# Two attentions: turned maxima and outputs in another place of the order, and the causal mask of query tiles 4 to 7 added by VectorE

## What was changed

Four things. In the second attention `turn` goes to the end of its entry of the row instead of the second place; in the first, `out` goes to the second place instead of the end. In the first attention a turning that is next in order is issued ahead of `weigh`. In the second, scores wider than 512 keys get no mask products: VectorE replaces the reduction by one operation that adds a bf16 table and takes the maximum. GpSimd makes this table, ahead of its other preparations.

```diff
--- before.py
+++ after.py
@@ -63,7 +63,7 @@
 AHEAD = 2
 LN_EPS, RMS_EPS = 1e-5, 1e-6
 MOD_SCALE = 0.1
-MASKED = -1e30
+MASKED, LOWEST = -1e30, -3e38
 
 
 class Program:
@@ -575,6 +575,8 @@
 
         qs, ks = ([first, sb(n, shape, F32R)] for n, first, shape in (("q", p.qs[0], Q_SHAPE), ("k", p.ks[0], K_SHAPE)))
         probs = [sb(f"p{j}", [P, GH, CH]) for j in range(2)]
+        tri = sb("tri", [P, S], BF16) if causal else None
+        tri_made = sem("tri_made") if causal else None
         row_max, neg_max, o_sb, rden, o_out = p.row_max, p.neg_max, p.o_sb, p.rden, p.o_out
         ring = [p.ps(f"a{layer}_ring{j}", [P, 2, CH], ctx) for j in range(2)]
         s_ps = [p.ps(f"a{layer}_s{j}", [P, CH], ctx) for j in range(3)]
@@ -651,9 +653,9 @@
                     here.append(("max", *units[u]))
                     u += 1
                 if i == 0 and g >= 0 and turned[0] < GROUPS:
-                    here.insert(1, ("turn", *turned))
+                    here.insert(len(here) if causal else 1, ("turn", *turned))
                 if i == 1 and done_before[0] >= 0:
-                    here.append(("out", *done_before))
+                    here.insert(len(here) if causal else 1, ("out", *done_before))
                 out.append(here)
             assert u == len(units)
             return out
@@ -734,6 +736,11 @@
         def _(pool):
             before.buffers(pool)
             clear_rows(p, qs[1], ks[1], rows_clear)
+            if causal:
+                nc.gpsimd.memset(tri[:], 0.0).then_inc(tri_made, 1)
+                pool.wait_ge(tri_made, 1)
+                nc.gpsimd.affine_select(out=tri[:, S - P:S], in_=tri[:, S - P:S], compare_op=ALU.is_ge, fill=MASKED, base=0,
+                                        pattern=[[-1, P]], channel_multiplier=1).then_inc(tri_made, 1)
             behind.prepare(pool)
 
         @block.scalar
@@ -768,6 +775,12 @@
                 ps, out = ring[number % 2], row_max[g % 2][:, c, h:h + heads, t]
                 width = (qt + 1) * P if causal else S
                 dve.wait_ge(ring_full, number + 1)
+                if causal and qt >= CT:
+                    scores = ps[:].rearrange("p b c -> p (b c)")[:, 0:width]
+                    if (g, c) == (0, 1):
+                        dve.wait_ge(tri_made, 2)
+                    nc.vector.tensor_tensor_reduce(scores, scores, tri[:, S - width:S], 1.0, LOWEST, ALU.add, ALU.max, out).then_inc(ring_free, 1)
+                    return
                 if width > CH:
                     scores = ps[:].rearrange("p b c -> p (b c)")[:, 0:width]
                 elif heads * width == 2 * CH:
@@ -839,7 +852,7 @@
                 for i in range(heads):
                     for lo in range(0, width, CH):
                         hi = min(width, lo + CH)
-                        added = causal and not filled and hi == width
+                        added = causal and P < width <= CH and hi == width
                         bank, at = (lo // CH, 0) if width > CH else (i // in_bank, i % in_bank * width)
                         yield hi - lo
                         if qt == h == i == lo == 0:
@@ -882,7 +895,7 @@
                     last.then_inc(s_full, 1)
 
             def turn_max(g, c, number):
-                pe.wait_ge(ring_free, turn_after[g, c])
+                pe.wait_ge(ring_free, max(turn_after[g, c], number - 1))
                 nc.tensor.transpose(ring[number % 2][0:GH * CT, 0, 0:P], row_max[g % 2][:, c, :, :].rearrange("p h t -> p (h t)"),
                                     p.ident[:]).then_inc(ring_full, 1)
 
@@ -961,6 +974,8 @@
                         heads = begin(keys_by_queries(g, c, kt))
                         for h in range(GH):
                             if h == GH - 1:
+                                while maxima[1] == 0:
+                                    make_next(maxima)
                                 for step in before:
                                     weigh(*step)
                             make_next(heads)
```

## The computation

```python
# x: (4, 1024, 256), 16 heads of 16
x = x + layernorm(attention_1(layernorm(x)))          # softmax over all keys, rotary positions
x = x + layernorm(ffn(layernorm(x)))
# inside ffn:
scores = einsum('bqhd,bkhd->bhqk', q, k) / sqrt(16)
scores = where(tril(ones(s, s)), scores, lowest)      # causal: the second attention
probs = softmax(scores)
attn = einsum('bhqk,bkhd->bqhd', probs, v) @ Wo.T
mod = 0.1 * tanh(attn @ A)
out = residual + (silu(h @ W_in.T + mod * (h @ A) @ B) * (h @ W_up.T)) @ W_down.T
```

## Where the time went without the edit

| what | value |
|---|---|
| time, median of 3 | 1987.44 us (1982.78 to 1992.25) |
| profiled execution: its time / its span | 1994.35 / 1992.4 us |
| busy, TensorE / VectorE / ScalarE / GpSimd | 92% / 68% / 55% / 15% |
| TensorE busy, 400 to 900 us (first attention) | 472.05 of 500 us |
| TensorE busy, 1350 to 1600 us (second attention) | 233.35 of 250 us |
| VectorE busy, same stretches | 417.67 and 183.62 us |
| granted clock, 1070 to 1110 / 1350 to 1600 us | 0.60 / 1.00 |
| maxima (L779), shortest (512 elements) / longest (1024) | 682 / 1229 ns |
| VectorE TENSOR_TENSOR over 128x512, one operand in PSUM (L1694), mean | 686 ns |
| chain that ended last: L905, L880, L749, L856 | 13%, 11%, 6%, 5% |

### Its profile

The page is one execution under the profiler, slowest core; times in us unless marked ns, Lnnn a source line. Parts: engine busy times, 40 slices in busy tenths (PEclk is TensorE's granted clock), DMA queues, the critical chain, the costliest instruction groups (busy, mean ns, idle before and its releaser), DMA issues.

```text
span 1992.4 us, 31450 instructions
## 1 busy us (share of the span) xinstructions
PE 1833.5 (92%) x11944; PEld 1043.4 (52%) x11960; DVE 1354.5 (68%) x1826; ACT 1096.6 (55%) x2066; POOL 301.3 (15%) x246
## 2 busy tenths in 40 slices
PE   6988999999999999996988999999999997999998
PEld 5773333333333333333654555555555545888886
DVE  6878888888888888834665677777777711333333
ACT  3321777777777777773331466666666643333332
POOL 4433000000000000001112253000000002334433
PEclk9995999999999999998997799999999967999999
DMA  6594344344334444002788774747364301112110
GB/s 235 201 286 78 46 60 62 50 60 61 49 49 59 60 60 62 18 10 68 262 257 243 113 111 67 93 76 97 55 92 58 57 7 46 43 49 77 42 43 22
DMA packets 176570, 173.43 MB, mean 87 GB/s; under 512 B 80076, under 2 KB 132828, under 8 KB 174396
## 3 DMA queue, kind: packets, MB, share of 16 engines
q1 hardware_dynamic: 172860, 164.09, 42.1%
q0 software_dynamic: 1648, 5.13, 1.0%
q10 hardware_dynamic: 1936, 2.50, 0.4%
HBM read 98.85 MB, written 71.30 MB: 85 GB/s over the span
## 4 chain that ended last, share of the span: by engine, by line
PE 52%; issue 24%; DVE 7%; ACT 6%; DMA 4%; POOL 4%; SPq 1%; POOLq 0%; DVEq 0%; ACTq 0%
PE a_o_ps L905 13%; PE a_s L880 11%; ACT a_p L749 6%; PE g_up_ps L1735 5%; PE a_ring L856 5%; PE g_down_ps L1774 5%; PE g_gate_ps L1735 4%; PE r_pair_ps L534 4%; DVE rmax L779 3%; PE f_row_ps L1346 2%; PE r_v_ps L521 1%; DMA g_whole<-in_w_gate 1%; DMA k_scr<-f_parts 1%; PE g_t_ps L1744 1%; PE f_unit_ps L1372 1%
## 5 line engine op out<-in xcount | busy, mean ns | idle before, releaser
L779 DVE TENSOR_REDUCE rmax<-a_ring 128x1 f32<-128x1024 f32 (+6 forms) x864 | 957.3, 1142 | 207.7 <-PE a_ring L827 127.9
L749 ACT ACTIVATE a_p<-a_s 128x512 f32<-128x512 f32 (+1 forms) x1632 | 847.8, 593 | 384.7 <-PE a_s L880 350.7
L905 PE MATMUL a_o_ps<-a_p,v 128*32 128x512 f32 (+3 forms) x3584 | 440.2, 571 | 0.8 <-ACT a_p L749 0.7
L856 PE MATMUL a_ring<-k,q 62*128 62x512 f32 (+3 forms) x896 | 353.4, 470 | 26.5 <-DVE rmax L779 24.6
L880 PE MATMUL a_s<-q,k 64*128 64x512 f32 (+3 forms) x1132 | 348.4, 400 | 17.0 <-ACT a_p L749 8.2
L856 PE MATMUL a_ring<-a_k,a_q 62*128 62x512 f32 (+3 forms) x896 | 328.5, 437 | 19.6 <-DVE rmax L779 17.6
L880 PE MATMUL a_s<-a_q,a_k 64*128 64x512 f32 (+3 forms) x1044 | 315.9, 396 | 17.1 <-ACT a_p L749 11.3
L880 PEld LDWEIGHTS a_s<-q,k 64*128 64x128 f32 x1132 | 177.4, 190 | 207.1 <-ACT a_p L749 178.9
L880 PEld LDWEIGHTS a_s<-a_q,a_k 64*128 64x128 f32 x1044 | 164.2, 192 | 180.2 <-ACT a_p L749 155.1
L856 PEld LDWEIGHTS a_ring<-k,q 62*128 62x128 f32 x896 | 157.9, 203 | 70.4 <-DVE rmax L779 55.1
L856 PEld LDWEIGHTS a_ring<-a_k,a_q 62*128 62x128 f32 x896 | 144.7, 184 | 44.6 <-DVE rmax L779 29.5
(11 more groups left out here) (177 smaller groups left out, 2308.8 us busy)
## 6 DMA issues: line engine op xcount, KB each, us to landing
v<-v_scr SPq DMA_DIRECT2D x64, 256.0 KB, 12.6
q<-q_scr SPq DMA_DIRECT2D x108, 128.0 KB, 7.2
k<-k_scr SPq DMA_DIRECT2D x54, 256.0 KB, 9.1
a_q<-q_scr SPq DMA_DIRECT2D x96, 128.0 KB, 7.3
a_k<-k_scr SPq DMA_DIRECT2D x48, 256.0 KB, 9.3
v_scr<-r_v SPq DMA_DIRECT2D x8, 1024.0 KB, 4.6
q_scr<-r_parts SPq DMA_DIRECT2D x16, 512.0 KB, 4.5
k_scr<-r_parts SPq DMA_DIRECT2D x16, 512.0 KB, 3.5
```

Source lines behind the costliest of these rows:

```text
L749: nc.scalar.activation(probs[j % 2][:, h:h + heads, lo:hi], s_ps[n % SB][:, 0:heads * (hi - lo)].rearrange("p (n w) -> p n w", n=heads), A ...
L779: nc.vector.tensor_reduce(out, scores, AX.X, ALU.max).then_inc(ring_free, 1)
L856: last = nc.tensor.matmul(ps[:, bank, at:at + hi - lo], q[rows, qt // CT, h + i, qt % CT * P:(qt % CT + 1) * P], k[rows, h + i, lo:hi], st ...
L905: last = nc.tensor.matmul(o_ps[h * VW:(h + 1) * VW, lo:CH], va[g % VSETS][:, kt, h, :], probs[j % 2][:, h, lo:CH], start=kt == 0, stop=kt ...
```

## A guess before measuring

TensorE was taken as nearly always busy in the second attention, VectorE nearly as loaded in second halves. 1987 - 13 (dropped products) - 7 (turnings) + 10 (table wait) = 1977 us, range 1952 to 2002.

## Timing with the edit

Change in run time: +1.7%.

The changed kernel took 2025.38 us (median of 4, 2015.31 to 2025.43) against 1987.74 us, the median of four runs of the kernel before. The recorded ratio is 1.0167, with an interval of 1.0136 to 1.0198 (the two medians alone would give 1.0189): slower, clear of the noise. The profiled execution has a span of 2023.5 us against 1992.4, so the two traces lie 31.1 us apart. The forecast was 1977 us, in 1952 to 2002.

The account below looks back on a forecast made before the run.

Parts of the forecast that it names:

- The dropped products free 26 us of TensorE, of which half, 13 us, come through.: Second attention: 512 fewer mask products save TensorE some 26 us; with VectorE nearly as loaded in second halves, 13 us gained.
- VectorE takes 0.05 to 0.1 us more per maximum.: Second attention, wide scores: adding the table runs at the reduction's rate; handing over the maximum costs 1 to 1.5 us per group.
- The opening waits 9 to 10 us for the table.: Start of second attention: GpSimd makes the table only after clearing rows, putting 9 to 10 us of wait onto the path.
- The moved turnings give 7 us in the first attention.: First attention: turnings ahead of the value products partly cover TensorE's waits, 0.2 us per half over 32 halves, 7 us gained.
- No term for the moved turning in the second attention.: Second attention: the forecast sum gave the moved turning there no gain or cost; turnings were counted only in the first attention.
- The rival of the prediction for a slower end: VectorE, 0.2 us slower per maximum, bounds second halves; none of the 26 us comes through, opening wait stays: about 1995 us; slower 0.24.

## Review

### Why the prediction was wrong, and what took the time

The main cause is TensorE's clock. Each group of the second, causal attention has a first half, of queries 0 to 511, and a second half, of queries 512 to 1023 with up to 1024 keys. Dropping the mask products of the wide scores, together with longer maxima on VectorE and turnings that wait for it, left TensorE thin at the opening of each second half, ahead of the turned outputs: busy 4.51 of 6 us, against 5.04 before. The granted clock then fell from 2.4 to 1.2 GHz, mostly for 3.4 us at a time, in 13 of the 14 groups between the first and the last, in none of which it had fallen in the profiled execution of the kernel before. A second half takes 23.73 us with the fall and 22.26 without; twelve such falls and one of 10.2 us (25.35) cost 12 x 1.47 + 3.09 = 20.7 of the 31.1 us between the profiled executions.

That it is the dropped products which bring on most of these falls is shown by putting them back. With the 512 mask products in the changed kernel again, and nothing else altered, the clock fell in one of the 14 groups and the kernel took 2000.93 us instead of 2025.38; the mean granted clock was 0.952 to 0.967 in its ten runs, and 0.940 to 0.945 in the four of the changed kernel. Not all of this gain lies in the counted groups: the two profiled executions are 26.0 us apart, of which the 14 second halves make 13.9, the first group's second half 2.8 and the last group's 9.0. The last one ran at the low clock in the kernel before too (29.15 us, as in the changed kernel, against 20.12), and from one execution each nobody can say whether the products put back changed that.

The Trainium skill, "TensorE: Matmul & The Clock Gate", section "HAM oscillation — how this bites in real kernels", describes a loop in which each repetition waits some 3 to 5 us for a DMA and TensorE comes back at the low clock every time. The trace agrees in that the clock falls again in nearly every repetition, and differs in the waits: in the 6 us ahead of a fall and at its start they are 0.2 to 0.8 us each, for VectorE and once for ScalarE, and none is for a DMA.

The causes seem to add up. The falls numbered 0 with the turnings alone, 1 with the dropped products alone, 5 with these two, 8 with dropped products and table, 13 with all three, and 1 with turnings and table but all products. So without the dropped products falls stay rare, and neither they nor the turnings alone brought many; the table alone was not run. How much the turnings and the table each add is not shown: the counts are those of one execution each. The execution with dropped products alone was untypically fast (1976.96 us at a mean clock of 0.963, median of ten 1987.25), the one with dropped products and table untypically slow (2008.6 us at 0.946, median 2000.19).

TensorE's busy time ahead of the turned outputs does not order these kernels by itself: 4.80 of 6 us goes with 8 falls (dropped products and table), 4.78 with 1 (all products, turnings and table). The next 4 us differ between the two, in groups without a fall: 3.30 us busy in the kernel with 8 falls, 3.71 in the one with 1. Over the 10 us together TensorE is busy 8.74 us in the kernel before and 8.77 with the turnings alone (no fall in either), 8.51 and 8.29 in the two kernels with one fall, 8.09 in both of those with 5 and 8, and 7.85 in the changed kernel with 13. This was found afterwards, and was not tested by a run.

What decides whether a given group falls is open: with the turnings in their old places, one group fell and one did not behind the same 4.80 of 6 us. Falls also come in rows of neighbouring groups, 34.1 us apart, and 34.14 us is what a group with a fall takes in the changed kernel (10.41 + 23.73). So where in time a group's thin place lies may count as well as how thin it is; no run tested that.

Now the steps.

*The dropped products free 26 us of TensorE, of which half, 13 us, come through.* This is the step that failed, in size and, above all, in kind. The kernel before with these products dropped alone (the mask then missing from the maxima of wide scores) measured 1987.25 us, 0.9982 of before with an interval that holds 1; its halves shortened by 0.31 and 0.06 us per group, 5.2 us over 14 groups. The second halves without a fall say the same in the two other pairs of kernels that differ in these products: 22.41 and 22.07 us with the turnings moved, 22.61 and 22.26 with turnings and table. The rest became waits: in one second half TensorE was busy 0.91 us less and idle 0.61 us more, for ScalarE (0.34 to 0.77 us) and VectorE (0.89 to 1.07). And the term had no place for the clock: that less work could lower it was not asked, and the falls cost 20.7 us where 13 us of gain were forecast.

*VectorE takes 0.05 to 0.1 us more per maximum.* Nearly so: the operation takes 1249 ns instead of 1220 for 1024 elements, and a read of the accumulator of 142 ns follows it, partly overlapped. With it, second halves without a fall take 22.81 us instead of 22.56 (products dropped in both), 0.25 us per group, less than the 1 to 1.5 us of work that was forecast.

*The opening waits 9 to 10 us for the table.* The mechanism was right: VectorE waited 10.33 us, and the first exponentials came 38.2 us behind the first maximum of this attention instead of 29.1 (27.6 with products dropped and turnings moved but no table). By the first copy of the outputs 6.8 us were left. TensorE's clock stayed at half for 44.4 us around this place instead of 34.1. With the table made ahead of the cleared rows the wait was 3.12 us, but only 2.6 us were left of that gain at the first copy. The stretch from the last copy of the first attention to this one also changes without the table, from 213.4 us with products dropped to 221.7 with the turnings moved, so its length alone proves nothing of the table.

*The moved turnings give 7 us in the first attention.* Wrong in sign: 5.6 us lost, 0.21 us in each of its halves, and the same with the turnings alone moved. The step read idle times of the weight load, 0.45 us behind the turned maxima and 0.77 behind the turned outputs, as waits of TensorE; the matmuls had none behind the turned maxima and 0.53 us behind the turned outputs. That one did go, but ahead of the value products both turnings wait for the running reduction: 0.38 us for the turned maxima and 0.49 for the turned outputs, means of 24 halves, with no matmul running. The scores behind them then wait for ScalarE, 0.91 us per half instead of 0.61. In all TensorE's idle time grew from 1.16 to 1.78 us per half, and the time in which a matmul ran shrank by 0.41 only.

*No term for the moved turning in the second attention.* It costs 0.41 us in first halves and gives 0.46 in second ones with the turnings alone, so it is nothing in sum; but TensorE's busy time in the 6 us ahead of the turned outputs is lower with the turnings moved than without: 4.51 against 4.80 us with table and dropped products, 5.00 against 5.04 in the kernel before.

The sum of the profiled execution: falls 20.7, opening (the stretch between the attentions) 6.9, first attention 5.6, first halves of the second attention 6.1, against second halves shorter by 14 x 0.61 = 8.5 and the end by 0.9: 29.9 of 31.1 us. The rival of the prediction for a slower end (VectorE the slowest engine, 1995 us) named neither the clock nor the size; its ground, 0.2 us more per maximum, measured 29 ns and a read of 142 ns.

### What to carry to other kernels

Work that is taken off TensorE can be worth little where short waits for another engine lie around it (here 5.2 of some 26 us), and can cost: look at the granted clock of each repetition, and at TensorE's busy time ahead of its thinnest place, before thinning it further. One profiled execution does not count falls of the clock; the mean clock of every run shows whether it is typical. Read waits of TensorE from the matmul rows, as matmuls can run while the weight load is idle (0.45 us of it here, and 0.24 of another 0.77). A constant that is made late in GpSimd's order is a wait for whoever reads it first; putting it ahead of the long fills cut that wait from 10.33 to 3.12 us here, though only 2.6 us were left of it at the first copy of the outputs.

### What the runs showed of the hardware

- The granted clock fell to half behind 6 us in which TensorE was busy 4.51 us, with no gap over 0.8 us. Falls lasted 3.4, 6.8 or 10.2 us; one of 3.4 us cost 1.1 to 1.6 us, one of 10.2 us 3.1 to 3.3 us.
- One program on one chip spread over 1989 to 2012 us (dropped products and table, ten runs), with mean granted clocks of 0.961 down to 0.945; the kernel before spread over 1971 to 2000 us (25 runs), with clocks of 0.969 to 0.951.
- VectorE's add of a bf16 table to PSUM scores with a maximum takes nearly the time of the plain reduction (1249 against 1220 ns at 1024 elements), plus 142 ns for the read of the accumulator, partly overlapped.
